# Ten more filler matmuls on TensorE in an attention and mixture-of-experts layer on eight cores

## The chip, the cores and the metric

One Trainium2 chip, all 8 cores, one program on each. The time of a run is the device time in microseconds of the slowest core. The kernel before took 81.14 us (median of 3 runs, 81.08 to 81.43).

## What is computed

```python
x = layernorm(x + linear_attention(x, W_qkv, W_out))      # x: 4 x 512 x 128, 16 heads of 8, chunks of 32
# q = (elu(x Wq) + 1) / sqrt(8), k = elu(x Wk) + 1, v = x Wv
# causal: num = sum_{m<=l} (q_l . k_m) v_m,  den = max(sum_{m<=l} q_l . k_m, 1e-6),  out = num / den, then @ W_out.T
x = layernorm(x + moe(x))
# router: sigmoid(x gate_w.T) + bias, best 4 of 8 groups by the sum of their best two, best 8 of 64 experts,
# weights normalised and times 2.5; 64 experts of width 88 and one shared expert of width 176:
# expert(x) = (silu(x Wg.T) * (x Wu.T)) Wd.T ; all experts are computed and weighed
```

## The kernel before

Each core owns 256 tokens (two tiles of 128) of one batch entry. It also projects keys and values of the 256 tokens ahead of them (masked to nothing on the cores that hold the first half). Nothing is exchanged between cores.

The program is written engine by engine by hand, in five instruction streams that are tied together by semaphores: what stands in TensorE's stream runs in that order. The stream of TensorE (the last of the functions printed below) goes through these stages:

- Six fillers (line 695) while the inputs load, then the projections of queries, keys and values (lines 697 to 701) and of the prefix (line 705, into bank 7 of PSUM).
- A wait for `fk`, the finished keys, which VectorE makes; then the scores of tile 0 (line 717, `scores(0)`), key transposes, the prefix state, running sums, `scores(1)`.
- `dent`, the denominators (line 759); `attended(0)`, which multiplies scores and values of tile 0 (lines 749 and 753) and waits for the causal masks that VectorE and GpSimd put on (`att`, line 306 on GpSimd).
- A wait for `rden`, the reciprocals of VectorE; their spread to all rows (line 768); `attended(1)`; the output projection of each tile (`output`, lines 772 and 775).
- Two fillers (line 781). Meanwhile VectorE and ScalarE compute the first layernorm and leave `x1s`.
- `tokens(0)`, two transposes of `x1s` (lines 785 and 786); one filler (line 793); `tokens(1)`; `logits(0)` and `logits(1)`, the router's matmuls (line 790), which wait for the copies `x1ts`.
- The 23 units of expert weights: gate and up products (`gate_up`, three matmuls for each product of 128x256, lines 801, 802 and 805) and down products (lines 844, 801 to 805, 852). This part is some 55 us long.

A filler is `keep_warm(n, dst)`: `n` matmuls of 128x128 by 128x512 in bfloat16 of a tile `idle` that holds zeros, written to a bank of PSUM that is free there. Nothing reads their result.

ScalarE and GpSimd split the expert weights of each unit into an upper part `wh` (line 345) and a lower part `wl` (line 315), ahead of TensorE. The raw weights are fetched by SyncE's queue once `in_const` has landed (lines 280 to 284).

Of the kernel before, what the change touches and what calls it, by code (L numbers as in the profile page):

```python
# [87 lines left out]
def build(nc, a_in, b_in, x_pre_in, const_in, pre_in, router_in, w_units, out):  # L88
# [7 lines left out]
    with ctx:  # L96
# [92 lines left out]
        bank = [psum[:, i, :] for i in range(8)]  # L189
# [493 lines left out]
        def _(pe):  # L683
# [3 lines left out]
            def keep_warm(n, dst=bank[6]):  # L687

                for _ in range(n):
                    mm(dst[:, :].rearrange("p (k c) -> p k c", k=4), idle[:, :],  # L690
                       idle[:, :].unsqueeze(1).to_broadcast([P, 4, P]), start=True, stop=True, skip_group_check=True)
# [12 lines left out]
            for c in range(PRE_TILES):  # L704
                last = mm(prekv[:, 2 * E * c:2 * E * c + 2 * E], x_pre[c], wkv, start=True, stop=True)
            last.then_inc(s_prekv, 1)
            pe.wait_ge(s_fk, 1)

            def scores(t):
# [34 lines left out]
            def attended(t):  # L744

                pe.wait_ge(s_att, 2 * (t + 1))
                pe.wait_ge(s_att_pool, 2 * (t + 1))
                for n in range(t + 1):
                    mm(numt[t], sm[:, n, :], fq[:, P * t:P * t + P], start=(n == 0), stop=False,  # L749
                       skip_group_check=True)  # L750
                for h in range(HQ):
                    for g in range(QUADS):
                        last = mm(numt[t][QW * g:QW * g + QW, :], vx[:, QUADS * t + g, QW * h:QW * h + QW],  # L753
                                  att[:, t, g, P * h:P * h + P], start=False, stop=True, skip_group_check=True)
                last.then_inc(s_numt, 1)
# [5 lines left out]
            last.then_inc(s_dent, 1)  # L761
            pe.wait_ge(s_sm, 1)
            attended(0)
            pe.wait_ge(s_rden, 1)
            pe.wait_ge(s_att_act, 2 * TILES)
            for g in range(QUADS):
# [4 lines left out]
            def output(t):  # L771
                mm(yb[t], x_own[t], ident, start=True, stop=False, skip_group_check=True)
                pe.wait_ge(s_ao, t + 1)
                pe.wait_ge(s_in_router, 16)
                mm(yb[t], aot[:, t, :], wo, start=False, stop=True, skip_group_check=True).then_inc(s_y, 1)
# [2 lines left out]
            pe.wait_ge(s_rdtc, 1)  # L778
            output(0)
            output(1)  # L780
            keep_warm(2, bank[3])

            def tokens(t):
                pe.wait_ge(s_x1, t + 1)
                transpose(x1tb[t], x1s[:, t, :], ident).then_inc(s_x1t, 1)
                transpose(x1tb_act[t], x1s[:, t, :], ident).then_inc(s_x1t_act, 1)

            def logits(t):
                pe.wait_ge(s_x1ts, t + 1)
                mm(lgb[t], x1ts[:, P * t:P * t + P], gw, start=True, stop=True).then_inc(s_lg, 1)  # L790

            tokens(0)
            keep_warm(1, bank[1])
            tokens(1)
            logits(0)
            logits(1)

            def split_product(dst, u, col, hi, lo, start, stop):
# [171 lines left out]
```

## Time and profile before

| what | value |
|---|---|
| median of the runs | 81.14 us (81.08 to 81.43) |
| the profiled execution's own time | 81.95 us |
| its span on the slowest core (core 7) | 80.4 us |
| spans of the eight cores | 78.1 to 80.4 us |
| TensorE matmuls busy | 71.3 us, 89% of the span |
| VectorE, ScalarE, GpSimd busy | 50.6, 47.7, 41.9 us |

The span runs from the first to the last instruction of a core. The profiled execution's time is 1.55 us longer than the span of its slowest core. PEclk or "clock" is the granted TensorE clock as a share of full speed: 1.00 is 2.4 GHz and 0.50 is 1.2 GHz.

### The profile page before, as it was taken

Reading aid. Unit: us, or ns where it says so; the run is one execution under the profiler, and the core shown is the slowest. Engines: PE = TensorE matmul, PEld = TensorE weight load, DVE = VectorE, ACT = ScalarE, POOL = GpSimd, SP = SyncE. Lnnn points to the kernel's source line nnn. Section 1 sums busy time; section 2 is a strip of 40 time slices with the busy share of each in tenths; the row PEclk is TensorE's granted clock in tenths of the full one; section 3 lists DMA queues with packets and bytes.
Section 4 is the critical chain, followed back from the end, with each engine's and each line's share of the span. In section 5 each row is a group of like instructions: output and inputs, shape, how many; then the busy total and the mean of one; then the engine's idle time right before and its main releaser. Section 6 shows DMA issues by size and latency. Waiting matters only on the chain.

```text
span 80.4 us, 1902 instructions; the slowest of 8 cores (78.1 to 80.4 us)
## 1 busy us (share of the span) xinstructions
PE 71.3 (89%) x561; PEld 63.7 (79%) x561; DVE 50.6 (63%) x132; ACT 47.7 (59%) x94; POOL 41.9 (52%) x36
## 2 busy tenths in 40 slices
PE   2996896897699999999999999999999999999900
PEld 1383492574399999999998999999999999999800
DVE  0008467316828798659976236669888888597170
ACT  0736685883894686956220655578997755585220
POOL 5000009969864498888700097757789660615000
PEclk9999999999965999999999999999999999999999
DMA  0651899999999600005667766750000000000002
GB/s 0 194 135 71 164 265 280 306 269 308 313 332 332 240 20 0 0 0 180 162 186 256 203 200 203 200 182 0 0 4 8 4 0 0 0 0 0 8 0 65
DMA packets 4474, 10.24 MB, mean 127 GB/s; under 512 B 496, under 2 KB 1520, under 8 KB 4464
## 3 DMA queue, kind: packets, MB, share of 16 engines
q1 hardware_dynamic: 4320, 10.05, 42.2%
q8 instruction: 5, 0.08, 0.4%
q10 hardware_dynamic: 144, 0.07, 0.3%
q14 instruction: 5, 0.04, 0.1%
HBM read 9.98 MB, written 0.13 MB: 126 GB/s over the span
## 4 chain that ended last, share of the span: by engine, by line
PE 70%; DMA 12%; issue 5%; DVE 5%; POOL 3%; SPq 2%; DVEq 0%; POOLq 0%
PE psum L802 17%; PE psum L801 17%; PE psum L805 17%; PE psum L844 12%; DMA raw<-w_units 6%; DMA in_const<-const_in 6%; POOL att L306 2%; PE psum L852 2%; PE psum L753 1%; DVE bns L488 1%; PE psum L898 1%; DVE rstd L496 1%; PE psum L749 1%; DVE yo L500 1%; DVE x1ts L506 1%
## 5 line engine op out<-in xcount | busy, mean ns | idle before, releaser
L315 POOL TENSOR_TENSOR wl<-raw,wh 128x512 fp32r<-128x512 f32 (+1 forms) x23 | 35.0, 1527 | 16.0 <-ACT wh L345 15.7
L801 PE MATMUL psum<-x1th,wh 128*128 128x256 f32 x92 | 28.3, 307 | 0.0
L802 PE MATMUL psum<-x1th,wl 128*128 128x256 f32 x92 | 26.7, 290 | 0.0
L805 PE MATMUL psum<-x1tl,wh 128*128 128x256 f32 x92 | 26.5, 288 | 0.0
L801 PEld LDWEIGHTS psum<-x1th,wh 128*128 128x128 f32 x92 | 18.1, 197 | 0.2
L802 PEld LDWEIGHTS psum<-x1th,wl 128*128 128x128 f32 x92 | 18.1, 196 | 0.2
L805 PEld LDWEIGHTS psum<-x1tl,wh 128*128 128x128 f32 x92 | 18.2, 198 | 0.0
L345 ACT ACTIVATE wh<-raw 128x512 fp32r<-128x512 f32 (+1 forms) x22 | 15.7, 722 | 0.0
L427 ACT ACTIVATE qx<-psum 128x512 f32<-128x512 f32 x12 | 7.2, 598 | 9.2 <-PE psum L805 9.1
L427 ACT ACTIVATE gates<-psum 128x512 f32<-128x512 f32 x11 | 6.6, 599 | 7.4 <-PE psum L805 6.9
L844 PE MATMUL psum<-att,raw 128*128 128x256 f32 x44 | 11.0, 378 | 0.0
L844 PEld LDWEIGHTS psum<-att,raw 128*128 128x128 f32 x44 | 7.7, 189 | 0.7
L591 DVE TENSOR_TENSOR att<-att,psum 128x512 f32<-128x512 f32 x10 | 6.6, 677 | 1.5 <-ACT rt L437 1.5
L586 DVE TENSOR_TENSOR att<-psum,qx 128x512 f32<-128x512 f32 x8 | 5.5, 684 | 2.0 <-ACT qx L427 2.0
L350 ACT ACT_TABLE_LOAD x4 | 5.1, 1283 | 2.3 <-POOL ones L295 2.2
L586 DVE TENSOR_TENSOR att<-psum,gates 128x512 f32<-128x512 f32 x7 | 4.8, 683 | 2.1 <-ACT gates L427 2.1
L801 PE MATMUL psum<-hhi,wh 128*128 128x256 f32 x20 | 5.7, 286 | 0.0
L300 POOL CAST wh<-raw 128x512 fp32r<-128x512 f32 x1 | 0.6, 609 | 9.8 <-DMA raw<-w_units 9.8
L802 PE MATMUL psum<-hhi,wl 128*128 128x256 f32 x20 | 5.6, 282 | 0.0
L805 PE MATMUL psum<-hlo,wh 128*128 128x256 f32 x20 | 5.6, 282 | 0.0
L591 DVE TENSOR_TENSOR psum<-psum,rt 128x512 f32<-128x512 f32 x8 | 5.5, 690 | 0.0
L595 DVE TENSOR_TENSOR hlo<-psum,hhi 128x512 fp32r<-128x512 f32 x8 | 5.4, 681 | 0.0
(128 smaller groups left out, 102.7 us busy)
## 6 DMA issues: line engine op xcount, KB each, us to landing
raw<-w_units SPq DMA_DIRECT2D x23, 384.0 KB, 6.7
in_pre<-pre_in SPq DMA_DIRECT2D x1, 208.5 KB, 4.6
in_a<-a_in SPq DMA_DIRECT2D x1, 192.0 KB, 2.6
in_b<-b_in SPq DMA_DIRECT2D x1, 130.5 KB, 2.7
in_xpre<-x_pre_in SPq DMA_DIRECT2D x1, 128.0 KB, 4.6
in_const<-const_in SPq DMA_DIRECT2D x1, 128.0 KB, 4.5
in_router<-router_in SPq DMA_DIRECT2D x1, 128.0 KB, 6.0
out<-yo SPq DMA_DIRECT2D x1, 64.0 KB, 1.6
```

The costliest lines, as they stand in the source:

```text
L306: G.affine_select(part, part, pattern=[[0, HQ], [1, P]], compare_op=ALU.is_ge, fill=0.0, base=0, channel_multiplier=-1).then_inc(s_att_poo ...
L315: G.tensor_tensor(wl[:, u % W_SLOTS, 0:width(u)], raw[:, u % RAW_SLOTS, 0:width(u)], wh[:, u % W_SLOTS, 0:width(u)].bitcast(f32), ALU.subt ...
L345: S.activation(wh[:, u % W_SLOTS, 0:width(u)], raw[:, u % RAW_SLOTS, 0:width(u)], ACT.Copy)\
L350: S.activation(warm[:, n:n + 1], ones[:, 0:1], func).then_inc(s_warm, 1)
L427: S.activation(sil[u % SIL_SLOTS], gbk[u % G_BANKS][:, :], ACT.Silu).then_inc(s_silu, 1)
L586: V.tensor_tensor(hidden(u), ubk[u % U_BANKS][:, :], sil[u % SIL_SLOTS], ALU.mult).then_inc(s_p, 1)
L591: V.tensor_tensor(h, h, (rtb if u < NATIVE else rt[:, :]).unsqueeze(1).to_broadcast([P, CPU, OWN]), ALU.mult).then_inc(s_h, 1)
L595: V.tensor_tensor(hlo[:, u % H_SLOTS, :], hidden(u), hhi[:, u % H_SLOTS, :].bitcast(f32), ALU.subtract).then_inc(s_hlo, 1)
L801: mm(dst, big, hi, start=start, stop=False, skip_group_check=True)
L802: mm(dst, small, hi, start=False, stop=False, skip_group_check=True)
L805: return mm(dst, big, lo, start=False, stop=stop, skip_group_check=True)
L844: last = mm(outb, raw[:, u % RAW_SLOTS, P * (2 * CPU + c):P * (2 * CPU + c) + P], hidden(u)[:, OWN * c:OWN * c + OWN], start=False, stop=T ...
```

## The change

`keep_warm` is called at three new places and with larger counts at two old ones; all added instructions are the same filler matmul.

```diff
@@ ahead of the first scores
             last.then_inc(s_prekv, 1)
+            keep_warm(2)
             pe.wait_ge(s_fk, 1)
@@ ahead of the wait for the reciprocals
             attended(0)
+            keep_warm(2, bank[7])
             pe.wait_ge(s_rden, 1)
@@ behind the second output projection
             output(1)
-            keep_warm(2, bank[3])
+            keep_warm(6, bank[3])
@@ between the transposes, and between the router's matmuls
             tokens(0)
-            keep_warm(1, bank[1])
+            keep_warm(2, bank[1])
             tokens(1)
             logits(0)
+            keep_warm(1, bank[1])
             logits(1)
```

That is 2 + 2 + 4 + 1 + 1 = 10 more fillers. The other engines' streams are not touched.

The first place is TensorE's stream from the prefix projection (`in_xpre`) to the first scores (`qx,fk`). Before:

```order
L705 MATMUL psum<-in_b,in_xpre 128x256 [waits s_in_xpre]
L705 MATMUL psum<-in_b,in_xpre 128x256
L717 MATMUL psum<-qx,fk 128x512 [waits s_fk,s_qx,s_qx_act]
L717 MATMUL psum<-qx,fk 128x512 x3
L726 MATMUL psum<-in_const,fk 128x128 [waits s_in_const]
```

Now:

```order
L705 MATMUL psum<-in_b,in_xpre 128x256 [waits s_in_xpre]
L705 MATMUL psum<-in_b,in_xpre 128x256
L690 MATMUL psum<-idle 128x512 x2
L718 MATMUL psum<-qx,fk 128x512 [waits s_fk,s_qx,s_qx_act]
L718 MATMUL psum<-qx,fk 128x512 x3
L727 MATMUL psum<-in_const,fk 128x128 [waits s_in_const]
```

Two fillers, which wait for nothing, now run between the prefix projection and the wait for the keys.

The second place is TensorE's stream from the output projection (`in_router,aot`) to the router's matmuls (`in_router,x1ts`). Before:

```order
L775 MATMUL psum<-in_router,aot 128x128 [waits s_ao,s_in_router]
L690 MATMUL psum<-idle 128x512 x2
L785 MATMUL psum<-in_const,x1s 128x128 [waits s_x1]
L786 MATMUL psum<-in_const,x1s 128x128
L690 MATMUL psum<-idle 128x512
L785 MATMUL psum<-in_const,x1s 128x128 [waits s_x1]
L786 MATMUL psum<-in_const,x1s 128x128
L790 MATMUL psum<-in_router,x1ts 128x64 [waits s_x1ts] x2
L801 MATMUL psum<-x1th,wh 128x256 [waits s_x1h,s_wl]
```

Now:

```order
L777 MATMUL psum<-in_router,aot 128x128 [waits s_ao,s_in_router]
L690 MATMUL psum<-idle 128x512 x6
L787 MATMUL psum<-in_const,x1s 128x128 [waits s_x1]
L788 MATMUL psum<-in_const,x1s 128x128
L690 MATMUL psum<-idle 128x512 x2
L787 MATMUL psum<-in_const,x1s 128x128 [waits s_x1]
L788 MATMUL psum<-in_const,x1s 128x128
L792 MATMUL psum<-in_router,x1ts 128x64 [waits s_x1ts]
L690 MATMUL psum<-idle 128x512
L792 MATMUL psum<-in_router,x1ts 128x64 [waits s_x1ts]
L804 MATMUL psum<-x1th,wh 128x256 [waits s_x1h,s_wl]
```

The run of fillers ahead of the transposes grows from two to six, the one between the transposes to two, and one stands between the router's two matmuls.

The third place is TensorE's stream around the reciprocals (`rden`), between the products of tile 0 and of tile 1. Before:

```order
L753 MATMUL psum<-att,vx 32x128 x16
L768 MATMUL psum<-rden,in_pre 128x64 [waits s_rden,s_att_act]
L768 MATMUL psum<-rden,in_pre 128x64 x3
L749 MATMUL psum<-fq,sm 128x128 [waits s_att,s_att_pool]
L749 MATMUL psum<-fq,sm 128x128
```

Now:

```order
L754 MATMUL psum<-att,vx 32x128 x16
L690 MATMUL psum<-idle 128x512 x2
L770 MATMUL psum<-rden,in_pre 128x64 [waits s_rden,s_att_act]
L770 MATMUL psum<-rden,in_pre 128x64 x3
L750 MATMUL psum<-fq,sm 128x128 [waits s_att,s_att_pool]
L750 MATMUL psum<-fq,sm 128x128
```

Two fillers now stand between the products of tile 0 and the wait for the reciprocals.

## Rows read from the trace of the kernel before

**Rows 1.** The profile's page: TensorE's granted clock in 40 slices, in tenths.

```profile
PEclk9999999999965999999999999999999999999999
```

**Rows 2.** Span and mean granted clock of each core.

```profile
core 0: 78.3 us, clock 1.000
core 1: 79.6 us, clock 0.979
...
core 4: 79.3 us, clock 0.978
core 5: 78.6 us, clock 1.000
...
core 7: 80.4 us, clock 0.979
```

**Rows 3.** Core 7, busy time by engine, clock, DMA share, GB/s, 24 to 26 us.

```profile
24.00:26.00 2.00, 2.00 (x11) 2.00 (x11) 1.73 (x18) 1.12 (x2) 0.73 (x1) 0.50 0.96 326
```

**Rows 4.** Core 7, TensorE in order of time: start, length, [idle before].

```profile
1.47 2.72 PE L690 MATMUL psum<-idle 128*128 128x512 bf16 x6 [1.47 <-DVE idle L528]
...
14.23 1.08 PE L753 MATMUL psum<-att,vx 128*32 128x128 f32 x32
15.24 0.45 PE L768 MATMUL psum<-rden,in_pre 32*128 32x64 f32 x8
16.26 0.68 PE L749 MATMUL psum<-fq,sm 128*128 128x128 f32 x4 [0.57 <-POOL att L306]
...
19.00 0.59 PE L690 MATMUL psum<-idle 128*128 128x512 bf16 x2
20.61 0.30 PE L785 MATMUL psum<-in_const,x1s 128*128 128x128 f32 x1 [1.02 <-DVE x1s L500]
...
20.85 0.38 PE L690 MATMUL psum<-idle 128*128 128x512 bf16 x1
21.38 0.30 PE L785 MATMUL psum<-in_const,x1s 128*128 128x128 f32 x1
...
22.24 0.41 PE L790 MATMUL psum<-in_router,x1ts 128*128 128x64 f32 x2 [0.26 <-DVE x1ts L506]
...
22.86 0.42 PE L805 MATMUL psum<-x1tl,wh 128*128 128x256 f32 x1
...
26.06 0.31 PE L805 MATMUL psum<-x1tl,wh 128*128 128x256 f32 x1
26.20 0.28 PE L801 MATMUL psum<-x1th,wh 128*128 128x256 f32 x1
...
30.00 0.28 PE L805 MATMUL psum<-x1tl,wh 128*128 128x256 f32 x1
```

**Rows 5.** Core 7, VectorE, first use of the spread reciprocals.

```profile
16.30 0.29 DVE L484 TENSOR_TENSOR aot<-psum,rdt 128x128 f32<-128x128 f32 x1 [1.50 <-ACT rdt L398]
```

**Rows 6.** Core 0, TensorE in order of time.

```profile
8.32 1.14 PE L717 MATMUL psum<-qx,fk 32*128 32x512 f32 x8 [0.33 <-DVE fk L540]
...
13.59 1.08 PE L753 MATMUL psum<-att,vx 128*32 128x128 f32 x32
15.22 0.45 PE L768 MATMUL psum<-rden,in_pre 32*128 32x64 f32 x8 [0.54 <-DVE rden L560]
...
20.75 0.30 PE L785 MATMUL psum<-in_const,x1s 128*128 128x128 f32 x1 [0.16 <-DVE x1s L500]
...
21.61 0.41 PE L790 MATMUL psum<-in_router,x1ts 128*128 128x64 f32 x2 [0.26 <-DVE x1ts L506]
```

**Rows 7.** Core 4, TensorE, the router's second matmul.

```profile
21.18 0.41 PE L790 MATMUL psum<-in_router,x1ts 128*128 128x64 f32 x2 [0.26 <-DVE x1ts L506]
```

**Rows 8.** Core 5, TensorE around the reciprocals, and the router's second matmul.

```profile
15.11 0.45 PE L768 MATMUL psum<-rden,in_pre 32*128 32x64 f32 x8 [0.24 <-DVE rden L560]
15.83 0.68 PE L749 MATMUL psum<-fq,sm 128*128 128x128 f32 x4 [0.26 <-POOL att L306]
...
21.80 0.41 PE L790 MATMUL psum<-in_router,x1ts 128*128 128x64 f32 x2 [0.26 <-DVE x1ts L506]
```

## The prediction, made blind

> **What bounds the kernel now.** I read the cores first, then TensorE's clock, then TensorE in order of time on four cores. The first view shows that one program makes spans of different lengths: 78.3 us on core 0, 78.6 on core 5, but 79.3, 79.6 and 80.4 on cores 4, 1 and 7 [rows 2]. The three cores not shown (2, 3, 6) have the pattern of core 0, with 78.1, 78.3 and 78.1 us at a mean clock of 0.996 to 1.000. The three long ones are those with a mean clock of 0.978 or 0.979. The reader is to see that length goes with clock, on cores of both dies.
>
> The page shows where the clock was lost on core 7: in two neighbouring slices of 2 us each, behind 22 us [rows 1]; between 24 and 26 us it is 0.50, the lower of TensorE's two levels (1.2 GHz, against 2.4) [rows 3]. That is where the first expert units run. It costs time one to one, because TensorE there waits for nobody. What it did before it fell: 1.02 us of waiting for `x1s`, three fillers, four short transposes, and 0.26 us of waiting for `x1ts` ahead of the router's second matmul at 22.24 [rows 4]. Core 0 had the same waits and kept its clock [rows 6]; so the stretch is near the edge of what brings the clock down, and whether a core falls differs from core to core.
>
> Price of a fall, in two ways. First, from the start of matmul to matmul on core 7: 15 steps from 22.86 to 26.06 us, (26.06 - 22.86) / 15 = 0.213 us each; then 32 steps from 26.20 to 30.00, 3.80 / 32 = 0.119 us each [rows 4]. 15 x (0.213 - 0.119) = 1.4 us. Second, from the router's second matmul to the end of the span, which leaves out all that went before: core 0 78.3 - 21.61 = 56.7 us and core 5 78.6 - 21.80 = 56.8, without a fall; core 7 80.4 - 22.24 = 58.2 and core 4 79.3 - 21.18 = 58.1, with one [rows 2, 6 to 8]. The difference is 1.4 us again, so nothing behind the low stretch gives any of it back. I take 1.4.
>
> Core 7 has a second handicap of 22.24 - 21.61 = 0.6 us at the router's second matmul: `attended(0)` and `attended(1)` came late because GpSimd's causal masks were late (0.57 us of waiting at 16.26, released by `att`) [rows 4].
>
> **The profiled execution against the median.** It took 81.95 us, span 80.4, so 1.55 us lie outside the span. The median of the runs, 81.14, corresponds to a slowest span of 81.14 - 1.55 = 79.6 us. That is core 1: a core with a fall and without core 7's lateness. All three runs lie within 81.08 to 81.43, so I read it as some core falling in every run, and seldom one that is also late.
>
> **The change, part by part.** A filler costs TensorE the difference of two fillers and one: 0.59 - 0.38 = 0.21 us at the high clock; six in 2.72 us at the start, about 0.45 each, at the low one [rows 4].
>
> - *Two ahead of the first scores*: 0.43 us against a wait for `fk` that core 0 shows as 0.33 us idle [rows 6]. A busy time includes the pipeline's tail, under which the next matmul can already start: the difference between 1.08 us length and 15.24 - 14.23 = 1.01 us to the next start in core 7 is the smallest tail that the rows show [rows 4]. With 0.33 + 0.07 the two nearly fit. Bounds: 0 and 0.1 us at the high clock; where the clock has not yet risen, 0.9 - 0.4 = 0.5 us. I take 0, since the high clock is the usual one here.
> - *Two ahead of the reciprocals*: on core 0 `attended(0)` starts at 13.59, so fillers can start at 14.60 and are through at 15.03, ahead of 15.22, where the reciprocals released TensorE [rows 6]. On core 5 the same place is at 15.11 after 0.24 idle [rows 8], so it moves by up to 0.43 - 0.24 = 0.2 us; on core 7 there was no wait, so it moves by the full 0.43 [rows 4]. What is queued behind it, `attended(1)`, waits on both for GpSimd anyway: 0.26 us on core 5, 0.57 on core 7 [rows 4, 8]. ScalarE's copy `rdt` moves along; its first reader runs at 16.30 on core 7, while its product is wanted only after `attended(1)`, at about 18 us [rows 5]. So 0; if GpSimd's cover were gone, 0.2 to 0.4 us.
> - *Four more behind the second projection*: 0.85 us in a wait of 1.02 [rows 4]. Cost 0, with 0.17 to spare. At the low clock six fillers from 19.00 would last to 21.7 and hold the transposes of 20.61 by 1.1 us.
> - *One more between the transposes*: on core 7 two fillers from 20.85 are through at 21.28, and the next transpose starts at 21.38 [rows 4]; on core 0 the wait there is 0.16 us [rows 6]. Cost 0 to 0.1; I take 0.
> - *One between the router's matmuls*: 0.21 in a wait of 0.26 us, the same on all four cores [rows 4, 6 to 8]. Cost 0.
>
> Together the last three put 1.28 us of matmul into the stretch from the projection to the router, which had some 1.4 us of waits. No row shows this stretch so full, so what it does to the clock lies between 0 (falls come as before) and -1.4 us (none). I take the full -1.4, as the stretch behind it, where TensorE never waits, keeps 1.00 to the end in the page's slices [rows 1], and five of eight cores kept it even with the waits.
>
> **Sum.** For the execution in the profile: 80.4 - 1.4 = 79.0 us on core 7, still the slowest, so 79.0 + 1.55 = 80.5. For the median: the cores that fell come down to 79.6 - 1.4 = 78.2, and the slowest is then one like core 5, 78.6. 78.6 + 1.55 = 80.15; the forecast is **80.1 us**, 1.3% below 81.14.
>
> **Rivals.**
> - *A late core paces.* No fall, but in most runs some core is as late as core 7: 80.5 us. For it: with eight cores one outlier is enough, and it no longer hides behind the falls. Against it: the three runs never showed a fallen core that late. Chance 0.15.
> - *The clock falls on some core all the same*, sooner or later in the stretch, or the waits were not its cause: 81.1 us, or 80.8 with part of it gone. For it: the waits shown are short, and core 0 had them and did not fall. TensorE: Matmul & The Clock Gate of the Trainium skill (section Why this matters for your kernels) asks only that long idle gaps between bursts of matmuls be avoided; by that rule gaps as short as these cost nothing, and the fillers would bring nothing. The trace has three cores at 0.50 after waits of at most 1.02 us, which speaks against it, and the measurement decides. Chance 0.20.
> - *Slower: fillers that run at the low clock hold the work behind them.* Place: the six behind the second projection. Price: 1.1 us on a core whose clock is already low there, on top of a fall, 81.1 + 1.1 = 82.2 us; ahead of the first scores 0.5 us on a core that still falls, 81.6. It decides if the clock of a core is low before the six have run, about 20.4 us. Against it: the page shows full clock in every slice up to 22 us [rows 1]. Chance 0.12.
> - *Slower: more TensorE work brings a whole die below full clock.* From about 22 to 76 us TensorE is dense on all cores and the clock stays at 1.00 [rows 1]; each lost tenth there would cost 5 us. The same page of the Trainium skill (section Part 1: The HAM clock gate) tells of a peak-current limiter that takes a die to 13/16 of the clock once three of its cores run dense matmuls, but not with all-zero operands. The added fillers multiply zeros, and no core's mean clock shows it here. Chance 0.01.
>
> **How the numbers follow.** The likeliest case, 80.1, has 0.52. The range runs from 79.7 (the slowest core like core 2, 78.1 + 1.55) to 81.2 (falls as before); beyond it lies little more than the slower cases, 0.13, and some scatter. A difference under 0.5%, 0.4 us, can't be told from none by this measurement. Faster: 0.52 + 0.15 = 0.67. Same: 0.20. Slower: 0.13.
>
> **What would show it.** Right: mean clock about 1.00 on all eight cores; 56.7 us from the router's second matmul to the end on every core; the transposes still released by `x1s` and the scores by `fk`, at the same times as before; no slice below 9 around 22 to 26 us. Wrong: any core at 0.98; a transpose that starts right behind the last filler; scores that start later than 8.4 us. The forecast rests most on the step that fuller stretches keep the clock up; if the clock is 1.00 everywhere and the time is still above 80.7, then a late core was the error.

## The result and the profile after

The changed kernel took **80.09 us** (median of 4 runs, 79.94 to 80.21) against 81.16 us (81.08 to 81.43) (4 runs) for the kernel before: a ratio of 0.9858, 95% interval 0.9822 to 0.9893. The forecast was 80.1 us. Medians here and below are of all executions; ratios and intervals leave out those in which one die ran long at a lower clock than the other, so the two can differ. The profiled execution took 80.02 us with a slowest span of 78.5 us, so 1.5 us lie outside the span, as before.

First the cores of the changed kernel, the view that stood at the head of the argument ([rows 2] of before): span and mean granted clock.

```profile
core 0: 78.4 us, clock 1.000
core 1: 78.0 us, clock 0.988
core 2: 78.1 us, clock 0.999
core 3: 78.2 us, clock 0.992
core 4: 78.1 us, clock 0.995
core 5: 78.3 us, clock 1.000
core 6: 78.3 us, clock 0.990
core 7: 78.5 us, clock 1.000
```

The long spans are gone: all eight lie within 0.5 us, where they lay within 2.3. But four cores still have a mean clock of 0.988 to 0.995. The page and a view by stretches say where. Page, clock in 40 slices (core 7, the slowest; [rows 1] before):

```profile
PEclk9999999999999999999999999999999999999999
```

Core 1, busy time of each engine by stretch, then granted clock, share of the DMA engines, GB/s:

```profile
core 1: us, PE busy (x) PEld busy (x) DVE busy (x) ACT busy (x) POOL busy (x), PEclk, DMA share, GB/s
22.00:26.00 4.00, 4.00 (x36) 4.00 (x35) 2.43 (x23) 3.67 (x10) 2.60 (x3) 1.00 1.01 324
...
74.00:76.00 2.00, 0.20 (x2) 0.01 (x1) 1.56 (x7) 0.59 (x2) 0.00 (x0) 1.00 0.00 0
76.00:78.00 2.00, 0.00 (x0) 0.00 (x0) 0.08 (x1) 0.00 (x0) 0.00 (x0) 0.54 0.22 66
```

From 22 to 26 us the clock is 1.00. Core 1 of the kernel before had 0.60 there, with 24 matmuls in the 4 us where there are 36 now:

```profile
22.00:26.00 4.00, 4.00 (x24) 4.00 (x23) 2.30 (x23) 2.54 (x7) 1.99 (x2) 0.60 0.97 330
```

What is left of low clock comes after the last matmul, while the output is written. It costs nothing: from the router's second matmul to the end of the span it is 56.8 us on core 1 with its mean clock of 0.988, and 56.8 on core 0 with 1.000.

TensorE of core 0, in order of time (start, length, what ended the idle time before; compare [rows 6]). The line numbers of the changed kernel are one to three higher: 718 is the scores, 770 the spread of the reciprocals, 787 and 788 the transposes, 792 the router.

```profile
6.55 1.47 PE L705 MATMUL psum<-in_b,in_xpre 128*128 128x256 f32 x4
7.85 0.60 PE L690 MATMUL psum<-idle 128*128 128x512 bf16 x2
8.38 1.14 PE L718 MATMUL psum<-qx,fk 32*128 32x512 f32 x8
...
13.61 1.08 PE L754 MATMUL psum<-att,vx 128*32 128x128 f32 x32
14.63 0.60 PE L690 MATMUL psum<-idle 128*128 128x512 bf16 x2
15.24 0.45 PE L770 MATMUL psum<-rden,in_pre 32*128 32x64 f32 x8
...
18.38 1.46 PE L690 MATMUL psum<-idle 128*128 128x512 bf16 x6
19.99 0.30 PE L787 MATMUL psum<-in_const,x1s 128*128 128x128 f32 x1
...
20.24 0.59 PE L690 MATMUL psum<-idle 128*128 128x512 bf16 x2
20.78 0.30 PE L787 MATMUL psum<-in_const,x1s 128*128 128x128 f32 x1
...
21.22 0.38 PE L690 MATMUL psum<-idle 128*128 128x512 bf16 x1
21.64 0.41 PE L792 MATMUL psum<-in_router,x1ts 128*128 128x64 f32 x2
```

The fillers lie in what was idle time. The router's second matmul starts at 21.64 us where it started at 21.61, and the 0.03 us are there already at the second pair of transposes (20.78 against 20.75); the scores start 0.06 us later (8.38 against 8.32). From the router's second matmul to the end of the span it is 78.4 - 21.64 = 56.8 us, and 56.7 to 56.9 on all eight cores. Core 1 has 78.0 - 21.25 = 56.8 and had 79.6 - 21.43 = 58.2; its router's second matmul, before and now:

```profile
21.43 0.41 PE L790 MATMUL psum<-in_router,x1ts 128*128 128x64 f32 x2 [0.25 <-DVE x1ts L506]
...
21.25 0.41 PE L792 MATMUL psum<-in_router,x1ts 128*128 128x64 f32 x2
```

### The profile page after: what moved, and what is told of

Its sections match the earlier page's. It is cut to its first block, busy times and chain, and to the rows that moved or that the text cites. A ratio compares the mean times of both kernels' runs of the same rounds, so it can differ in the third digit from the quotient of the medians.

```text
span 78.5 us, 1922 instructions; the slowest of 8 cores (78.0 to 78.5 us)
## 1 busy us (share of the span) xinstructions
PE 72.9 (93%) x571; PEld 63.7 (81%) x571; DVE 50.5 (64%) x132; ACT 47.7 (61%) x94; POOL 41.9 (53%) x36
## 4 chain that ended last, share of the span: by engine, by line
PE 91%; DVE 4%; issue 2%; DVEq 0%
PE psum L804 17%; PE psum L805 17%; PE psum L808 17%; PE psum L847 12%; PE psum L690 6%; PE psum L718 3%; PE psum L754 3%; PE psum L855 2%; PE psum L705 2%; PE psum L750 1%; DVE bns L488 1%; PE psum L699 1%; PE psum L697 1%; PE psum L701 1%; PE psum L901 1%
## 5 line engine op out<-in xcount | busy, mean ns | idle before, releaser
L804 PE MATMUL psum<-x1th,wh 128*128 128x256 f32 x92 | 27.7, 301 | 0.0
L805 PE MATMUL psum<-x1th,wl 128*128 128x256 f32 x92 | 25.9, 281 | 0.0
L808 PE MATMUL psum<-x1tl,wh 128*128 128x256 f32 x92 | 25.8, 280 | 0.0
L804 PEld LDWEIGHTS psum<-x1th,wh 128*128 128x128 f32 x92 | 17.3, 189 | 0.3
L805 PEld LDWEIGHTS psum<-x1th,wl 128*128 128x128 f32 x92 | 17.4, 189 | 0.2
L808 PEld LDWEIGHTS psum<-x1tl,wh 128*128 128x128 f32 x92 | 17.4, 189 | 0.0
L690 PE MATMUL psum<-idle 128*128 128x512 bf16 x19 | 6.4, 457 | 1.5 <-DVE idle L528 1.5
```

What stands on the lines that cost most here:

```text
L804: mm(dst, big, hi, start=start, stop=False, skip_group_check=True)
L805: mm(dst, small, hi, start=False, stop=False, skip_group_check=True)
L808: return mm(dst, big, lo, start=False, stop=stop, skip_group_check=True)
```

## The experiments

Twelve kernels in three groups of four; the kernel before was timed beside each group. The first and the last group ran on one chip, the second on another; the chip of the first measurement is not on record. The groups differ from that measurement in one thing that has to be known to read the times: all kernels, the kernel before too, have on most cores a stretch of the expert units at a granted clock of 0.81, which makes both about 2 us longer (last section). So only differences within a group are read, and, free of it, the clock between 22 and 26 us, which lies ahead of that stretch.

"Falls" is the number of cores of the profiled execution whose mean clock between 22 and 26 us is below 1.00. "Long" is the number of cores, over all executions of the kernel, with a span of 81.2 us or more. I chose 81.2 because in the profiles of the groups the cores with a stretch at 0.81 alone end at 79.1 to 80.9 us, one that was late too at 81.3; those with a fall as well at 80.9 to 81.6. So "long" misses some falls, and counts some cores that were only late. One execution of e3, which took 103.14 us and was disturbed on all cores, is left out of its count.

| kernel | fillers added | time | before | difference | falls | long |
|---|---|---|---|---|---|---|
| before, first measurement | 0 | 81.16 | | | 3 of 8 | |
| changed, first measurement | 10 | 80.09 | 81.16 | -1.07 | 0 of 8 | |
| e1 | 6, all behind the projection | 82.47 | 83.34 | -0.87 | 0 of 8 | 3 of 72 |
| e2 | 4, all early | 83.36 | 83.34 | +0.02 | 4 of 8 | 29 of 96 |
| e3 | 4 behind the projection | 82.43 | 83.34 | -0.91 | 0 of 8 | 1 of 40 |
| e4 | 3 taken away | 83.54 | 83.34 | +0.20 | 4 of 8 | 47 of 96 |
| before, beside e1 to e4 | 0 | 83.34 | | | | 55 of 184 |
| e5 | 1 + 1, transposes and router | 82.07 | 83.11 | -1.04 | 0 of 8 | 0 of 48 |
| e6 | 2 behind the projection | 82.09 | 83.11 | -1.02 | 0 of 8 | 0 of 48 |
| e7 | 14 | 82.72 | 83.11 | -0.39 | 0 of 8 | 5 of 64 |
| e8 | 6, and masks first | 82.13 | 83.11 | -0.98 | 0 of 8 | 0 of 56 |
| before, beside e5 to e8 | 0 | 83.11 | | | | 10 of 88 |
| e9, the changed kernel | 10 | 82.32 | 83.36 | -1.04 | 0 of 8 | 2 of 56 |
| e10 | 1 behind the projection | 82.67 | 83.36 | -0.69 | 0 of 8 | 2 of 48 |
| e11 | 1 at the router | 82.33 | 83.36 | -1.03 | 0 of 8 | 3 of 56 |
| e12 | 2, and masks first | 82.21 | 83.36 | -1.15 | 0 of 8 | 0 of 48 |
| before, beside e9 to e12 | 0 | 83.36 | | | | 23 of 88 |

### e1: only behind the projection

```diff
             last.then_inc(s_prekv, 1)
-            keep_warm(2)
             pe.wait_ge(s_fk, 1)
...
             attended(0)
-            keep_warm(2, bank[7])
             pe.wait_ge(s_rden, 1)
```
(against the changed kernel)

> The changed kernel without its four early fillers (two ahead of the first scores, two ahead of the reciprocals); the six behind the second projection, two between the transposes and one between the router's matmuls stay. Theory (the gain is the clock kept up behind the router, and the waits from the projection to the router are what brought it down): the whole gain, 80.0 to 80.2 us, and no core below 1.00 between 22 and 26 us; first scores at 8.32, not 8.38. Rival (the early fillers raise the activity that matters, or the gain needs all five places): some core falls, 80.8 to 81.2.

Measured: 82.47 us against 83.34, no core below 1.00 from 22 to 26 us. The absolute times named in the expectation did not come, for the stretch at 0.81; the difference, -0.87, is most or all of the gain; there is no interval for it. With no fall in the profile, the early fillers aren't needed. Without them the scores of core 0 start at 8.31 us again, as expected.

### e2: only the early fillers

```diff
             last.then_inc(s_prekv, 1)
+            keep_warm(2)
             pe.wait_ge(s_fk, 1)
...
             attended(0)
+            keep_warm(2, bank[7])
             pe.wait_ge(s_rden, 1)
```
(against the kernel before, as in all that follow unless said otherwise)

> The kernel before plus only the four early fillers. Theory: no core is helped, because the low stretch starts behind 21.6 us and follows the waits of 18.5 to 22 us; 81.0 to 81.3 us, and on two to four of eight cores 58.1 us from the router's second matmul to the end. Rival (early fillers count): 80.1 to 80.5, all cores at 56.7 to 56.9.

Measured: 83.36 against 83.34 us, ratio 0.9945, interval 0.9881 to 1.0008; cores 1, 2, 6 and 7 fall. The interval alone doesn't rule out a small gain; the four falls do rule out that the early fillers prevent them, and 30% of the cores are long, as many as in the kernel before. Core 1 by stretch:

```profile
18.00:20.00 2.00, 0.98 (x6) 0.27 (x4) 1.56 (x7) 1.31 (x4) 2.00 (x2) 1.00 0.96 306
20.00:22.00 2.00, 1.58 (x10) 1.36 (x10) 1.14 (x5) 1.96 (x4) 2.00 (x3) 0.87 0.99 329
22.00:24.00 2.00, 2.00 (x11) 2.00 (x10) 0.81 (x5) 1.78 (x6) 0.57 (x1) 0.50 1.00 296
24.00:26.00 2.00, 2.00 (x15) 2.00 (x15) 1.62 (x20) 0.76 (x3) 1.28 (x1) 0.77 0.99 325
```

TensorE is busy for 0.98 and 1.58 of 2 us from 18 to 22, and then the clock goes to 0.50, as in the kernel before. Core 0 of the same execution is busy for 0.99 and 1.57 us in the same stretches and keeps its clock: what decides which cores fall isn't shown. What is filled ahead of 18 us doesn't prevent a fall.

### e3: four more behind the projection, nothing else

```diff
-            keep_warm(2, bank[3])
+            keep_warm(6, bank[3])
```

> The kernel before with six instead of two fillers behind the second projection and nothing else changed. Theory: these four carry 0.85 of the 1.28 us that the change adds to the stretch, so most or all of the gain: 80.1 to 80.4 us, at most now and then a fallen core. Rival (the small gaps between transposes and router matmuls are what matters): 81.0 to 81.2, as before.

Measured: 82.43 us, ratio 0.9873 (0.9832 to 0.9915), no fall. These four give what e1's six give (82.47).

### e4: the old fillers of the stretch taken away

```diff
-            keep_warm(2, bank[3])
...
-            keep_warm(1, bank[1])
```

> The kernel before without its two fillers behind the second projection and its one between the transposes. Theory (emptier stretch, more cores fall, but each pays the same 1.4 us and the slowest core sets the time): mean spans go up, five or more of eight cores at 58.1 us behind the router's second matmul, while the time rises little, 81.1 to 81.6 us. If the low stretch also began earlier or lasted longer, 82 us or more. Rival (the fall has nothing to do with what stands in this stretch): same number of fallen cores as before, two to four, and 81.1.

Measured: 83.54 us, ratio 1.0027 (0.9994 to 1.0059). Core 0 by stretch:

```profile
18.00:20.00 2.00, 0.56 (x4) 0.20 (x2) 1.48 (x8) 1.31 (x4) 2.00 (x2) 1.00 0.94 300
20.00:22.00 2.00, 1.37 (x10) 1.27 (x10) 1.23 (x5) 1.87 (x4) 2.00 (x3) 0.93 1.01 332
22.00:24.00 2.00, 2.00 (x12) 2.00 (x11) 0.72 (x4) 1.88 (x6) 0.66 (x1) 0.50 1.00 310
24.00:26.00 2.00, 2.00 (x14) 2.00 (x14) 1.70 (x21) 0.65 (x3) 1.28 (x1) 0.72 0.96 316
```

The profile's count is 4 of 8, not the five or more that were expected: it fits the rival's two to four as well. Over all executions 47 of 96 cores are long against 55 of 184, 49% against 30%. That would mean more falls, but a fall that costs more makes a core long too, and core 2 shows one: its clock is at 0.50 from 21 us on, and it needs 60.65 us from the router's second matmul to the end where core 3, with an equal stretch at 0.81, needs 59.00: 1.65 us. Core 0 against core 1 is 60.35 - 59.01 = 1.34 us, and e2 has 60.33 - 59.00 = 1.33. So with three fillers fewer more cores are long, but whether more fall isn't shown. The time hardly moves, which fits that one fallen core of eight is enough to set it.

### e5 and e6: two fillers, in two places

e5:

```diff
             tokens(0)
-            keep_warm(1, bank[1])
+            keep_warm(2, bank[1])
             tokens(1)
             logits(0)
+            keep_warm(1, bank[1])
             logits(1)
```

> The kernel before plus only the two single fillers: a second one between the transposes and one between the router's matmuls (0.43 us of matmul). Theory (what counts is how much of the stretch is filled): part of the gain, fewer cores fall, but with eight cores one is mostly left and the slowest sets the time, 80.7 to 81.1 us. Rival (the last gaps ahead of the expert units decide): all of the gain, 80.1.

e6:

```diff
-            keep_warm(2, bank[3])
+            keep_warm(4, bank[3])
```

> The kernel before with four instead of two fillers behind the second projection: half of the four that e3 adds. Theory: the same amount of matmul as e5 in another place, so the same result as e5, 80.7 to 81.1 us. Rival (the threshold lies lower): 80.1, as with all of them.

Measured: 82.07 us, ratio 0.9888 (0.9832 to 0.9944), and 82.09 us, ratio 0.9881 (0.9826 to 0.9936). That the two places are worth the same held; that two fillers would give only a part did not. Both have the whole gain, no fall in the profile and no long core in 48, where the kernel before had 10 of 88. Two fillers are 0.43 us of matmul, a third of the 1.28 us that the change adds to this stretch.

### e7: too many

Against the changed kernel:

```diff
-            keep_warm(6, bank[3])
+            keep_warm(10, bank[3])
```

> The changed kernel with ten instead of six fillers behind the second projection. Ten at 0.213 us from 18.38 end their streaming at 20.5 us, where the transpose started at 19.99 on core 0. Theory (cover of 1.6 us, then one to one): 0.5 us later than the changed kernel, 80.6 us, the clock at 1.00. Rival (later work catches up): 80.1.

Measured: 82.72 us, 0.6 us behind e5, e6 and e8 of the same group; ratio to before 0.9960 (0.9893 to 1.0028). TensorE of core 0:

```profile
18.31 2.32 PE L690 MATMUL psum<-idle 128*128 128x512 bf16 x10
20.46 0.27 PE L787 MATMUL psum<-in_const,x1s 128*128 128x128 f32 x1
...
21.95 0.41 PE L792 MATMUL psum<-in_router,x1ts 128*128 128x64 f32 x2
```

The transpose starts 20.46 - 18.31 = 2.15 us behind the first filler, where it was 19.99 - 18.38 = 1.61: the fillers, not `x1s`, now release it, 0.54 us late. To the router's matmul 0.16 us of that is won back (1.49 us between the two, 1.65 in the changed kernel). What is left is 0.54 - 0.16 = 0.38 us. Over the eight cores of the profile the router's second matmul starts at 21.80 us on average, where it is 21.49 in e8: 0.3 us. The other 0.2 to 0.3 of the measured 0.6 us isn't explained; the runs of this kernel scatter from 81.86 to 83.13.

### e8: the causal masks ahead of the first weights

e1, and on GpSimd:

```diff
-            upper_weights(0)
             causal_part(0, 2)
             causal_part(0, 3)
-            split_weights(0)
             causal_part(1, 2)
             causal_part(1, 3)
+            upper_weights(0)
+            split_weights(0)
             split_weights(1)
```

> e1 with another order on GpSimd: all four causal masks ahead of the upper part of the first expert unit's weights, which waits for a transfer. It takes away what held core 7 back by 0.6 us in the profile before. Theory (a late transfer now and then paces the slowest core): same as e1 where no core is late, and the slowest span at 78.1 to 78.4 instead of up to 78.6, so 0 to 0.2 us faster than e1, 79.9 to 80.1. Rival (the later splits of the weights reach TensorE's first expert units late): slower, 80.3 or more, with waits of TensorE for wl.

Measured: 82.13 us, ratio 0.9880 (0.9824 to 0.9936); e5 and e6 without it have 82.07 and 82.09. No gain, no loss. GpSimd of core 5:

```profile
11.41 1.22 POOL L306 TENSOR_SCALAR_AFFINE_SELECT att<-att 128x512 f32<-128x512 f32 x2 [9.26 <-ACT att L392]
13.66 1.22 POOL L306 TENSOR_SCALAR_AFFINE_SELECT att<-att 128x512 f32<-128x512 f32 x2 [1.02 <-ACT att L392]
...
15.59 7.45 POOL L315 TENSOR_TENSOR wl<-raw,wh 128x512 fp32r<-128x512 f32 x6
```

The masks now wait only for ScalarE, as meant, and six lower parts are through at 23.0 us without TensorE waiting for one.

### e9 to e12: the changed kernel again, one filler, and the smallest set with e8's order

e9 is the changed kernel.

> The changed kernel as it is, on the chip of the next three, as the mark they are read against. Where a stretch of the expert units is at a granted clock of 0.81, as in the runs e1 to e8, both kernels are longer by the same 1 to 2 us; the difference to the kernel before stays what it was at first: 1.0 to 1.1 us faster. Rival (the extra matmuls bring on longer stretches at 0.81): less than 0.7 us faster.

Measured: 82.32 us, ratio 0.9841 (0.9769 to 0.9913), the first measurement's 0.9858 again, now with the stretch at 0.81.

e10:

```diff
-            keep_warm(2, bank[3])
+            keep_warm(3, bank[3])
```

> The kernel before with three instead of two fillers behind the second projection, one filler (0.21 us) added. e5 and e6, with two more, already gave about 1.0 us and had no core at 0.50 ahead of the end. Theory (the fall needs the stretch just as empty as it was): part or all of the gain, 0.4 to 1.0 us faster, some cores still fall. Rival (one isn't enough): less than 0.3 us faster.

e11:

```diff
             logits(0)
+            keep_warm(1, bank[1])
             logits(1)
```

> The kernel before with one filler more between the router's two matmuls, nothing else. Theory (amount, not place, counts): the same as e10 within 0.3 us. Rival (the place next to the expert units counts more, or less): a difference to e10 of 0.4 us or more.

Measured: e10 82.67 us, ratio 0.9873 (0.9802 to 0.9945), e11 82.33 us, ratio 0.9852 (0.9788 to 0.9915). Neither has a fall in its profile; their longest spans are 81.3 and 81.4 us, where the kernel before reached 82.3. One filler of 0.21 us in the stretch gives most or all of the gain, where four ahead of it (e2) left the falls: this is the sharpest sign that the fall hangs on the stretch. Whether e10 is really 0.3 us behind e11 stays open: their runs overlap (82.12 to 82.82 and 82.08 to 82.94). e10's profile has one core, core 6, that was late for the reason of core 7 in [rows 4]; its TensorE:

```profile
13.81 0.46 PE L749 MATMUL psum<-fq,sm 128*128 128x128 f32 x2 [0.79 <-POOL att L306]
...
16.22 0.68 PE L749 MATMUL psum<-fq,sm 128*128 128x128 f32 x4 [0.56 <-POOL att L306]
```

e12 is e6 with e8's order on GpSimd.

> Two more fillers behind the second projection (e6) and GpSimd's causal masks all ahead of the first unit's weights (e8): the smallest set of fillers that has shown the whole gain, with what holds a core back when its first transfer lands late taken away. Theory: as fast as the changed kernel or up to 0.2 us faster. Rival (fewer fillers leave an occasional fall): 0.3 us slower than the changed kernel or more.

Measured: 82.21 us, ratio 0.9836 (0.9777 to 0.9896), 0.1 us ahead of the changed kernel, which is within the scatter. With two fillers instead of ten it is no slower; that it is better isn't shown.

## Why the prediction was right

**What bounded the kernel** was read rightly: the slowest core was one whose clock had fallen around 22 us. That core 0 had the same waits and kept its clock holds too: it waited 1.01 us ahead of its first transpose, a wait that [rows 6] don't show. The 11 profiles of kernels with at least one filler more in the stretch from the projection to the router (the changed kernel, e1, e3 and e5 to e12) have no fall on any of 88 cores; the three without (before, e2, e4) have 11 on 24.

**The price of a fall, 1.4 us**, held: 58.2 against 56.8 us from the router's second matmul to the end, on core 1 of before and after. The median fell by 1.07 us, less than 1.4, for the reason the sum gave: the slowest core is now another one. The sum had 78.6 us for it, measured 78.5 in the profile and 78.4 to 78.6 in the four executions. That the forecast met the median within 0.01 us is luck: the sum gave 80.15, and the four executions lie between 79.94 and 80.21.

**The fillers' own cost.** Taken as 0, measured 0.03 us at the router on core 0. The bound of 0 to 0.1 us ahead of the first scores held: 0.06 us on core 0 and 0.05 on core 7, where the prefix projection took 1.47 us instead of the 1.03 of core 3, so that the fillers started at 7.85 us, and nothing on core 3, where they ran at 6.79 and the scores still waited 0.94 us for `fk`. Behind the reciprocals, between the transposes and at the router the waits covered them.

**Steps that missed.** First, one of the signs: "mean clock about 1.00 on all eight cores" did not come (0.988 on core 1), since the clock is low at the end too, where TensorE has nothing left to do. The mean over a span was a poor sign; the clock of the stretch was the right one. Second, "the transposes still released by x1s and the scores by fk" held for the transposes of core 0 to 0.03 us, but the scores on cores 0 and 7 start right behind a filler. Third, who is slowest: I expected a core like core 5, held by GpSimd, at 78.6; it was core 7, held by nobody's masks, at 78.5, and next core 0 at 78.4: the two on which the early fillers held the scores. The number held, the picture didn't. Fourth, not a step of the sum but of the thinking behind e5, e6 and e10: how much filling it takes. I took the end of the falls to need the full 1.28 us of added matmul or at least a good part; 0.21 us was enough for the profiles of e10 and e11, 0.43 us for those of e5 and e6.

**The rivals.** *A late core paces*: no such execution among the first four (spans up to 78.6 us); it exists (e10's profile), and is too rare to move a median. *The clock falls all the same*: not on any of 88 cores in the profiles. The other executions have only spans and mean clocks. In the profiles of e2 and e4 a fall together with the longest stretch at 0.81 gives a mean clock of 0.932 or 0.933, and no core without a fall, in any profile of the groups, is below 0.945. A mean of 0.936 or less, which only part of the falls reach, is found on 62 of 360 cores of the kernel before, on 48 of 192 of e2 and e4, and on none of 536 of the ten kernels with a filler more in the stretch. So their 16 long cores don't have the clock of such a fall. The rule quoted from the Trainium skill (TensorE: Matmul & The Clock Gate, section Why this matters for your kernels) would have made the fillers worthless; the trace disagrees, since the clock came down on 3 of 8 cores behind waits of 1.02 us and less, and stayed up with one filler more. *Slower, fillers at the low clock*: TensorE was at 1.00 when the six ran, on every core; e7 shows its kind, fillers that hold the transposes, with 0.54 us where I had priced 1.1. *More work brings the clock below full*: in the first measurement it did not occur. In the groups a clock of 0.81 does occur, but in the kernel before as well (mean clocks of 0.93 to 0.97 on most of its cores, as in the others), and the difference of the change is the same with it (-1.04) as without (-1.07).

## What to carry to other kernels

Look at span and granted clock of every core, by stretch, before looking for work to save: here 1.3% lay in the clock of 3 us behind a thin stretch, and fillers in a wait gave it back, where they were put into the thin stretch and were no longer than the wait. With eight cores the time is that of the unluckiest one, so a cause that hits three of eight cores costs most of its price (1.07 of 1.4 us here), one that hits half of them hardly more (e4), and only removing it from all pays. Once enough is filled, stop: four more fillers, which outlasted the wait, cost 0.6 us by the medians, of which the trace shows 0.3.

## What the runs showed of the hardware that was not expected

A granted clock between the two levels, 0.81, for 7 to 15 us amid the expert units; in the profiles of e1, e3, e10 and e11 it comes a second time on some cores, for about 6 us. Two cores of e9 (the changed kernel), by stretch; first core 4:

```profile
24.00:26.00 2.00, 2.00 (x19) 2.00 (x19) 1.75 (x21) 1.67 (x4) 1.55 (x2) 1.00 0.93 309
...
28.00:32.00 4.00, 4.00 (x32) 3.89 (x31) 3.69 (x15) 2.74 (x5) 3.00 (x4) 0.84 0.00 0
32.00:36.00 4.00, 4.00 (x27) 3.80 (x27) 3.32 (x7) 2.52 (x5) 3.43 (x2) 0.81 0.14 42
36.00:40.00 4.00, 4.00 (x23) 3.64 (x22) 4.00 (x8) 1.13 (x2) 1.96 (x2) 0.81 0.45 154
40.00:44.00 4.00, 4.00 (x25) 3.70 (x24) 1.52 (x3) 0.60 (x1) 0.00 (x0) 0.89 0.65 178
44.00:48.00 4.00, 4.00 (x31) 3.84 (x30) 1.28 (x2) 2.22 (x4) 1.70 (x1) 1.00 0.85 220
```

then core 0, which keeps its clock:

```profile
32.00:36.00 4.00, 4.00 (x29) 3.79 (x28) 3.80 (x8) 2.48 (x5) 3.51 (x3) 1.00 0.29 98
36.00:40.00 4.00, 4.00 (x30) 3.79 (x29) 3.53 (x6) 1.01 (x2) 1.48 (x1) 1.00 0.58 177
```

and the spans and clocks of the same execution:

```profile
core 0: 78.1 us, clock 0.992
core 1: 78.6 us, clock 1.000
core 2: 80.1 us, clock 0.961
core 3: 80.3 us, clock 0.953
core 4: 80.4 us, clock 0.960
core 5: 80.2 us, clock 0.958
core 6: 80.0 us, clock 0.968
core 7: 80.0 us, clock 0.968
```

It costs core 4 2.1 us (80.4 - 21.63 = 58.8 us from the router's second matmul to the end, against 78.1 - 21.39 = 56.7 on core 0). In every profile of the groups it comes to pairs of cores alike: 0 and 1 are spared here, 2 and 3, 4 and 5, 6 and 7 are not. And it ends while TensorE is as busy as before, at about 42 us on core 4 (0.89 as the mean from 40 to 44). The Trainium skill (TensorE: Matmul & The Clock Gate, section Part 1: The HAM clock gate) tells of a limiter that takes a whole die to 13/16, which is 0.81, while three of its cores run dense matmuls. The level agrees with the trace. That it takes a whole die doesn't: cores 0 and 1 of the same four ran dense at 1.00; nor that it lasts as long as the load. What decides when and which pair is hit stays open: the kernel before and the changed kernel ran at 1.00 on every core from 26 to 72 us in the profiles of the first measurement.
